# Moving the router's side work to earlier steps beside an attention loop: wide product in runs of four, normalization in steps 15 to 17

## The edit

The slots of the router's later pieces are set anew for all iterations except the last one (`LAST` keeps the old ones). The wide product `u` (16 pieces of 128x128 by 128x512) comes in runs of four in steps 7 to 10, in place of runs of 3, 3, 2, 3, 3, 2 in steps 7 to 12; these runs hold for the last iteration too. The activation moves from step 13 to step 11, the second product `y` from steps 14 and 15 to 13 and 14, the offset `y_in` from 16 to 15, moments and root (`var3`, `sd3`) from 18 to 16, the normalization `f1` from 19 to 17, its transposes `f` from 20 to 18, and their copy out `f_out` from 20 to 19. From `r` on, all stays.

```diff
-AT = {"var1": -5, "z": -4, "h1": -3, "x": -5, "kxmm": -4,
+PLACES = {"var1": -5, "z": -4, "h1": -3, "x": -5, "kxmm": -4,
       "kx": 0, "h1b": 1, "var2": 2, "sd2": 3, "t": 3, "t_out": 3, "h2": 4, "h2a": 6, "h2b": 7, "h": 8, "h_out": 9,
-      "s": 11, "s_out": 12, "u": 14, "silu": 26, "y": 28, "y_in": 32, "var3": 36, "sd3": 37, "f1": 38,
-      "f": 40, "f_out": 41, "r": 42, "r_in": 46, "r_exp": 47, "r_sum": 48, "pick": 49, "pos": 52, "place": 54, "rows": 58,
+      "s": 11, "s_out": 12, "u": 14, "silu": 22, "y": 26, "y_in": 31, "var3": 33, "sd3": 33, "f1": 34,
+      "f": 37, "f_out": 38, "r": 42, "r_in": 46, "r_exp": 47, "r_sum": 48, "pick": 49, "pos": 52, "place": 54, "rows": 58,
...
+LAST = {**PLACES, "h": 8, "h_out": 9, "s": 11, "s_out": 12, "u": 14, "silu": 26, "y": 28, "y_in": 32, "var3": 36, "sd3": 37, "f1": 38,
+        "f": 40, "f_out": 41, "r": 42, "r_in": 46, "r_exp": 47, "r_sum": 48, "pick": 49, "pos": 52, "place": 54, "rows": 58}
...
                         experts = b1 is None and b2 is None
+                        AT = LAST if experts else PLACES
...
                                             if n == 7:
                                                 mm.then_inc(s("u_mm"), 1)
-                                            if n in (2, 5, 7):
-                                                yield AT["u"] + 6 * o + 2 * (2, 5, 7).index(n) + 2
+                                            if n % 4 == 3:
+                                                yield AT["u"] + 4 * o + n // 2 + 1
```

## What the kernel has to compute

```python
def _mlp_ln(s, W1, b1, W2, b2, g, b):
    h = jax.nn.silu(s @ W1 + b1) @ W2 + b2
    return _ln(h, g, b)
...
cat = jnp.concatenate([w[0] * h, w[1] * t, w[2] * m, w[3] * n, w[4] * r, w[5] * s], axis=-1)
return _mlp_ln(cat, int_W1, int_b1, int_W2, int_b2, int_g, int_be)
...
# _L0_ffn_ref
probs = jax.nn.softmax(x @ Wr + br, axis=-1)
topk_p, topk_e = jax.lax.top_k(probs, K)
...
x = x + _L0_attn_ref(_L0_cond_ref(x, ...), ...)
x = x + _L0_ffn_ref(_L0_cond2_ref(x, ...), ...)
x = x + _L1_attn_ref(_L1_cond_ref(x, ...), ...)
x = x + _L1_ffn_ref(_L1_cond2_ref(x, ...), ...)
return x
```

## Baseline

| what | value |
|---|---|
| time, median of 3 runs | 2503.29 us (2501.73 to 2511.53) |
| profiled execution | 2497.44 us, span 2495.6 us |
| TensorE (PE) busy | 2065.9 us, 83% of the span |
| VectorE (DVE) busy | 1341.9 us, 54% |
| ScalarE (ACT) busy | 981.3 us, 39% |
| GpSimd (POOL) busy | 856.1 us, 34% |
| mean granted TensorE clock | 0.887 of full speed |

### Its profile

One profiled execution on the slowest core, in us unless ns is written; L12 is line 12 of the kernel. 1 busy time (PEld: TensorE's weight loads), 2 busy tenths in 40 slices (PEclk: granted clock), 3 DMA queues, 4 the chain that ended last, 5 costly groups with the idle time before them and its releaser, 6 DMA issues. The chain is left out here.

```text
span 2495.6 us, 33646 instructions
## 1 busy us (share of the span) xinstructions
PE 2065.9 (83%) x11838; PEld 1316.1 (53%) x11838; DVE 1341.9 (54%) x3618; ACT 981.3 (39%) x2431; POOL 856.1 (34%) x586
## 2 busy tenths in 40 slices
PE   6518889879878879879879879889999499898987
PEld 5305555555555555555555555456778345454545
DVE  2356856756756857757756753532111155555545
ACT  2004545635635635635635535522222133323231
POOL 0162625435435435436336331131000242414121
PEclk9659898888889988989979888989999799899998
DMA  7100020021020020020020022043345420303000
GB/s 255 45 2 18 1 70 26 1 87 26 1 87 26 1 87 26 1 87 26 3 85 26 1 79 66 18 166 114 134 149 182 146 70 1 86 0 86 0 30 18
DMA packets 67427, 145.88 MB, mean 58 GB/s; under 512 B 16356, under 2 KB 42074, under 8 KB 62946
## 3 DMA queue, kind: packets, MB, share of 16 engines
q1 hardware_dynamic: 51434, 93.79, 11.2%
q0 software_dynamic: 15872, 50.35, 7.1%
HBM read 114.64 MB, written 29.46 MB: 58 GB/s over the span
## 5 line engine op out<-in xcount | busy, mean ns | idle before, releaser
L1216 ACT ACTIVATE att_buf<-att_buf,nmin 128x384 f32<-128x384 f32 (+3 forms) x512 | 287.3, 561 | 422.2 <-DVE nmin L1575 421.9
L1023 PE MATMUL bank<-kk,qT 32*128 32x512 f32 (+2 forms) x1024 | 292.8, 612 | 36.9 <-DVE nmin L1575 36.0
L773 POOL TENSOR_TENSOR big<-ex_at,kx 128x2048 f32<-128x2048 f32 x64 | 236.0, 3720 | 101.9 <-DVE xt_na L1329 56.6
L1050 PE MATMUL bank<-ident,att_buf 128*128 128x128 f32 x1280 | 226.8, 309 | 30.6 <-ACT att_buf L1224 25.2
L1224 ACT COPY att_buf<-bank 128x384 f32<-128x384 f32 (+3 forms) x512 | 209.0, 408 | 33.7 <-remote 17.8
L720 POOL TENSOR_TENSOR big<-kx 128x1280 f32<-128x1280 f32 x64 | 162.8, 2574 | 170.3 <-ACT kx L1127 151.8
L1064 PE MATMUL bank<-att_buf,vp 128*32 128x128 f32 x2560 | 205.7, 294 | 17.5 <-issue 16.1
L1564 DVE TENSOR_TENSOR att_buf<-bank,wdiag 128x128 f32<-128x128 f32 x384 | 92.7, 283 | 215.5 <-PE bank L1028 197.8
L1050 PEld LDWEIGHTS bank<-ident,att_buf 128*128 128x128 f32 x1280 | 163.0, 160 | 45.5 <-ACT att_buf L1216 38.3
L785 POOL DMA_INDIRECT buf_d<-nB,sidx x64 | 62.7, 980 | 340.9 <-DVE sidx L1448 323.8
L1064 PEld LDWEIGHTS bank<-att_buf,vp 128*32 128x32 f32 x2560 | 128.5, 115 | 68.5 <-issue 61.4
(11 more groups left out here) (352 smaller groups left out, 4054.5 us busy)
## 6 DMA issues: line engine op xcount, KB each, us to landing
big<-in_eW SPq DMA_DIRECT2D x16, 1024.0 KB, 8.0
kk<-in_eW SPq DMA_DIRECT2D x16, 1024.0 KB
buf_d<-zero SPq DMA_DIRECT2D x8, 640.0 KB
xt_na<-in_xT SPq DMA_DIRECT2D x8, 512.0 KB, 3.6
nA<-in_xN SPq DMA_DIRECT2D x8, 512.0 KB, 7.6
x_d<-x SPq DMA_DIRECT2D x8, 512.0 KB, 3.5
x<-x_d SPq DMA_DIRECT2D x8, 512.0 KB, 3.5
out<-qf SPq DMA_DIRECT2D x8, 512.0 KB, 2.9
```

Source lines behind the costliest of these rows:

```text
L773: pool.tensor_tensor(pv[:, c * P:(c + 1) * P, :].rearrange("p (h d) o -> p o h d", d=DH), spread(ex[:, t, :, 8 * c:8 * c + 8], 3, DH), spr ...
L1023: pe.matmul(bank[u % 2][:, 0:n], qT[r:r + 32, g, i * P:(i + 1) * P], kk[r:r + 32, g, T * i * P:T * i * P + n], start=True, stop=False)
L1050: mm = pe.transpose(bank[3 + u % 2][:, j * P:(j + 1) * P], pr[:, u % NPR, j * P:(j + 1) * P], ident[:])
L1216: act.activation(pr[:, u % NPR, 0:n], pr[:, u % NPR, 0:n], ACT.Exp, scale=-1.0, bias=nmin[:, u % 4:u % 4 + 1], accum_out=rsum[:, i, h:h + ...
```

## Forecast, written ahead of the run

TensorE runs nearly gapless and VectorE's maxima decide where gaps open; 3 - 1.3 = +1.7 us in each of six iterations, some 10 us, and nearly nothing in the other two, gave 2513 us, range 2484 to 2535.

## On the chip

The edit cost 2.4% of the run time.

The changed kernel takes 2565.45 us (median of 10 runs, 2560.54 to 2571.00) against 2505.72 us (10 runs) for the kernel before: a ratio of 1.0235, 95% interval 1.0213 to 1.0257. Ratios, and differences of times, leave out executions that were over 1.5% longer than the fastest one of the same kernel. The profiled execution took 2560.21 us, its span 2558.4 us, 62.8 us more than before.

What follows compares the result with a forecast made beforehand.

Steps and rivals of the forecast that it cites:

- about 3 us of it would come back as waits: Steps 11 and 12: of 4.8 us moved to steps 7 to 10, about 3 us return as TensorE waits for VectorE's maxima.
- 1.3 us off the sum: Second product: its 1.30 us wait for the activation goes, since two steps now lie between them.
- +1.7 us in each of the six iterations: Iterations with all three streams: about 3 us of waits less 1.3 us for the activation, some 10 us in all.
- nearly nothing in the other two: The two iterations without all three streams: nearly no added time.
- the normalization as free: VectorE work only moved from steps 16 to 19 to steps 15 to 17; its 1.83 us wait moves along, not gone.
- The way to the other side: Step 20's 1.83 us and activation's 1.30 us waits end, softmax hidden: about 3 us gained over seven iterations, about 2482 us; faster 0.27.

## Looking back

### Why the prediction was right in its direction and wrong in its size

**The main cause.** The change takes five of the sixteen pieces of the router's wide product out of steps 11 and 12 of the attention loop, where TensorE had 4.8 us to spare because VectorE was at the softmax of the token stage, and puts them into steps 7 to 10, where TensorE had no gap. Steps 7 to 10 get 4.29 us longer, steps 11 and 12 get only 1.08 us shorter, and TensorE waits 0.97 and 2.50 us there for VectorE's maxima. Moving these pieces and nothing else made the kernel 1.61% slower (0.91 to 2.31%), where the whole change made it 2.35% slower. With steps 11 and 12 filled again, by doing five useless pieces in steps 9 and 10 so that five real ones come later, the kernel was 0.54% slower than before (0.12 to 0.97%): more work, less time.

**Right: slower, and by this mechanism.** The prediction was that TensorE would begin step 11 later by the length of the five pieces, 4.8 us, and that about 3 us of it would come back as waits in steps 11 and 12. Measured are 0.97 + 2.50 = 3.5 us of waits, and 3.2 us net by the end of step 12 (4.29 - 1.08). The five pieces lengthen steps 7 to 10 by 4.29 us, a little less than the 4.8 us that was reckoned with.

**Right, but the wait changed its place: the activation.** The prediction took 1.3 us off the sum because the second product would no longer wait for the activation. That wait is gone. But ScalarE's 3.8 us for it (1.26 us for both halves, and two table loads of 1.28 us) now delay the exponentials of step 13 and the copies behind them, and TensorE waits 1.19 us for those. In the iteration behind the loop, which has no token softmax, that wait is 2.22 us. With the activation moved as well as the five pieces, steps 13 to 15 of a loop iteration were 2.5 us longer than with the pieces moved alone, though the whole iteration was shorter (5.69 us over before, against 7.43), as the clock was low less often in later steps.

**The step that failed: the sum of "+1.7 us in each of the six iterations" and "nearly nothing in the other two".** It counted waits alone, 3 us for the pieces less 1.3 us for the activation, took the normalization as free, and gave no reason for the other iterations. Measured were +9.07 us in each of the six and +10.66 us in the one behind the loop, 65.1 us together, where the prediction had 10. Three terms were missing or at nothing:

1. *The clock.* The gaps cost more than their length. With these five pieces moved and nothing else, 14.6 us of the 54.4 us lost in the seven iterations are longer waits; the other 39.8 us are the same products at a slower pace. Right behind the two gaps step 13 took 4.46 us in place of 2.50, with 0.14 us of waits in it and nothing added. With the gaps filled it took 2.51 us. That is 1.8 us an iteration, 11 us of the 39.8 in the six; another 16 us lie in steps 19 to 21, 27 and 28, and most of the rest in the iteration behind the loop, in stretches where no wait was added, and that these follow from the two gaps is not shown. The mean granted clock over the whole kernel was 0.873 with the pieces moved alone and 0.892 with the gaps filled. In the whole change the pace is 25.3 of 65.1 us. The Trainium skill (TensorE: Matmul & The Clock Gate, Part 1) says that the slow clock is the default and that recent activity lifts it; step 13's two lengths agree.
2. *The normalization's own cost.* It was taken as moved, with its wait of 1.83 us. In steps 16 to 19 the waits were 0.36, 0.56, 0.57 and 1.83 us before, 3.3 us in all (the last one ends as step 20 begins); now they are 2.18, 0, 1.69 and 0.96, 4.8 us. Besides, the products of steps 16 to 18 take 3.8 us more: 1.1 us are the eight turning products that came there from step 20, the rest is the clock, which is at its lower level in parts of these steps. Moving root, normalization and turning alone made the kernel 0.73% slower (0.36 to 1.11%). Read from the trace, and not tried one by one, there are two reasons: the normalization takes 3.7 us in the six loop iterations, where it took 1.38 (see the last section), and the root comes with two table loads, behind which the turning of step 18 waits 1.15 us for ScalarE.
3. *The iteration behind the loop.* It has no token stage, and the prediction put it at nearly nothing. It loses 10.66 us all the same in the profile, and 16.66 us in a second profile of the same kernel: steps 7 to 10 are 4.29 us longer there too, steps 11 and 12 have waits of 0.96 and 0.53 us, and TensorE waits 2.22 us in step 13 behind the activation's table loads and 1.91 us in step 18 behind those of the root.

**The way to the other side** was that the earlier normalization would end the wait of 1.83 us before step 20. It fell to 0.96 us, and steps 19 to 21 are 5.93 us shorter, most of it because the clock is no longer low in step 20 and the turning products have left it. But steps 16 to 18 are 6.18 us longer, with those products, new waits and the low clock: the loss was moved rather than ended. With root, normalization and turning moved alone, steps 16 to 18 were 6.09 us longer and steps 19 to 21 only 1.16 us shorter.

**Left open.** Steps 27 and 28 take 8.0 us together at the upper clock, and 11.1 to 12.7 us when it is low in a part of them. It was low there in three of the six loop iterations before, in all six after and with the five pieces moved alone, and in one with steps 11 and 12 filled again. It was low in none when the activation was moved as well as the pieces, when the second product was moved too, or when root, normalization and turning were moved alone. No work of the change lies there, and the traces don't say why a small shift in time decides it. The length of a wait alone does not: in the kernel with the two steps filled, the second product behind the same wait of 1.30 us as before took 3.3 to 3.5 us in four of the six loop iterations and 2.0 us in the other two.

### What to carry to other kernels

Filler work is worth its full length only in the step where the engine would have waited; before packing it into fewer and earlier steps, read from the timeline whether TensorE had a gap there, and which engine makes the steps it leaves. A gap on TensorE should be priced at its length plus the slower pace of the products behind it, so that in a case like this even useless products can pay, compared with leaving the steps empty. A ScalarE function with another table (3.8 us here for 1.3 us of work) belongs in a step that has other TensorE work to cover it.

### What the runs showed of the hardware that was not expected

**Useless work made the kernel faster.** Five added pieces of 0.95 us in each iteration took the kernel in which only the five pieces are moved from 1.61% to 0.54% over before, each measured beside the kernel before on its own chip; a loop iteration lost 3.24 us in place of 7.43.

**VectorE's normalization stood still beside a GpSimd product.** Its four products took 3.68 us together after the change and 1.38 us before; one of them took up to 2.71 us where the median of all is 0.41. The timelines of GpSimd and of VectorE in one loop iteration of the changed kernel (start and length in us):

```profile
1050.52 3.69 POOL L776 TENSOR_TENSOR big<-ex_at,kx 128x2048 f32<-128x2048 f32 x1 [3.37 <-DVE xt_na L1332]
```

```profile
1051.64 3.68 DVE L1356 TENSOR_SCALAR nB<-nB,mv 128x256 f32<-128x256 f32 x4
```

The GpSimd product began at 1050.52 us, before VectorE's four, and ended at 1054.21 us (start plus length); VectorE's end at 1055.32. Just before them, beside the same GpSimd product, VectorE's maxima (0.28 us each) and the reciprocal (0.18 us) took as long as in the kernel before. This is in all six loop iterations of the changed kernel, and not in the one behind the loop, which has no such GpSimd product (1.38 us there). The Trainium skill (SBUF — State Buffer, Who interferes with whom) says that a VectorE instruction that runs in a mode with two ports, as a tensor with a scalar can, contends with GpSimd, and that the one that issues first holds the shared ports for the whole instruction while the other is blocked; these rows agree with it, and do not show in which mode the products ran. No run here took the GpSimd product away, so this is read from the trace and not tried.
